# One W1 chunk three steps later, the last block's halves ahead of an exponential, x1 turned in heads 2 and 3, and the last output rows in two halves

## The diff under test

Chunk 4 of W1 moves from step 23 to step 26. For the last block of layer 0 the subtraction and the exponential of pair 4 (`less_max(4)`, `exp_e(4)`) move behind the block's halves. The first turn of x1 moves from pair 23 to 34, the second from 36 to 37. The output is stored in five parts, the last 128 rows as two halves of 208 columns, in two banks. `spread` turns only the 32 valid columns in its last tile.

```diff
-W1_STEPS = [*range(19, 24), *range(27, 37), 40]
+W1_STEPS = [*range(19, 23), *range(26, 37), 40]
...
-X1T_AT = [PAIRS + 10, 2 * PAIRS + 10, 3 * PAIRS + 7, 3 * PAIRS + 10]
+X1T_AT = [2 * PAIRS + 8, 2 * PAIRS + 11, 3 * PAIRS + 7, 3 * PAIRS + 10]
+OUT_PARTS = [*((n, 0, OWN) for n in range(KT - 1)), (KT - 1, 0, OWN // 2), (KT - 1, OWN // 2, OWN)]
...
-        def out_bank(n):
-            return o_ps[:, n, 0:OWN] if n < 3 else z_ps[:, 0, 0:OWN]
+        def out_bank(c):
+            n, i0, i1 = OUT_PARTS[c]
+            return o_ps[:, n, 0:OWN] if c < 3 else z_ps[:, c - 3, 0:i1 - i0]
...  # sync
-                for n in range(KT):
-                    sp.wait_ge(out_sb, n + 1)
-                    sp.dma_start(out[n * P:(n + 1) * P, :], x1_t[:, n]).then_inc(out_st, 16)
+                for c, (n, i0, i1) in enumerate(OUT_PARTS):
+                    sp.wait_ge(out_sb, c + 1)
+                    sp.dma_start(out[n * P:(n + 1) * P, i0:i1], x1_t[:, n, i0:i1]).then_inc(out_st, 16)
...  # vector
-                    if s == E_STEP + 8:
-                        less_max(4)
                 block_low(NB - 1)
+                less_max(4)
                 weigh(3)
...  # scalar
-                    if s == E_STEP + 9:
-                        exp_e(4)
                 block_high(NB - 1)
+                exp_e(4)
                 rectify(4)
...  # tensor: spread
-                        mm = nc.tensor.transpose(bank[:, t * P:(t + 1) * P], columns[:, t:t + 1].broadcast_to((P, P)),
-                                                 ident[:])
+                        rows = P if t < OT - 1 else LAST_OWN
+                        mm = nc.tensor.transpose(bank[:, t * P:t * P + rows],
+                                                 columns[0:rows, t:t + 1].broadcast_to((rows, P)),
+                                                 ident[0:rows, 0:rows])
...  # tensor: out_product(c, heads), and the adding of x1 on vector, go by OUT_PARTS in the same way
-                                mm = nc.tensor.matmul(out_bank(n), w1_16[h][:, k, ws, n * P:(n + 1) * P],
-                                                      zh16[h][:, zs, k], start=h == 0 and k == 0 and m == 0,
+                                mm = nc.tensor.matmul(out_bank(c), w1_16[h][:, k, ws, n * P:(n + 1) * P],
+                                                      zh16[h][:, zs, k, i0:i1], start=h == 0 and k == 0 and m == 0,
```

More of the change, by code:

```diff
@@ L652, in _ @@
                                  ).then_inc(w1s_in[c % W1S_RING], 16)
-                for n in range(KT):
-                    sp.wait_ge(out_sb, n + 1)
-                    sp.dma_start(out[n * P:(n + 1) * P, :], x1_t[:, n]).then_inc(out_st, 16)
-                sp.wait_ge(out_st, 16 * KT)
+                for c, (n, i0, i1) in enumerate(OUT_PARTS):
+                    sp.wait_ge(out_sb, c + 1)
+                    sp.dma_start(out[n * P:(n + 1) * P, i0:i1], x1_t[:, n, i0:i1]).then_inc(out_st, 16)
+                sp.wait_ge(out_st, 16 * len(OUT_PARTS))
             @block.gpsimd
@@ L1276, in _ @@
                 dve.wait_ge(x1t_done, KT)
[L1277 to L1280, removed]
+                for c, (n, i0, i1) in enumerate(OUT_PARTS):
+                    dve.wait_ge(out_ps, c + 1)
+                    nc.vector.scalar_tensor_tensor(out=x1_t[:, n, i0:i1], in0=out_bank(c), scalar=ocoef[:],
+                                                   in1=x1_t[:, n, i0:i1], op0=ALU.mult, op1=ALU.add
+                                                   ).then_inc(out_sb, 1)
             @block.scalar
@@ L1850, in _, with out_product @@
                         spread(o_ps[:, 0], cc3[:, 3]).then_inc(c_bank, 1)
-                def out_product(n, heads):
+                def out_product(c, heads):
+                    n, i0, i1 = OUT_PARTS[c]
                     for h in heads:
@@ L1865, in _ @@
                 row_sums(H - 1)
-                for n in range(1, KT):
-                    if n == KT - 1:
+                for c in range(1, len(OUT_PARTS)):
+                    if c == KT - 1:
                         pe.wait_ge(z_norm, H * KT)
-                    out_product(n, range(H - 1))
+                    out_product(c, range(H - 1))
                 pe.wait_ge(z_lo, H * KT)
-                for n in range(KT):
-                    out_product(n, [H - 1]).then_inc(out_ps, 1)
+                for c in range(len(OUT_PARTS)):
+                    out_product(c, [H - 1]).then_inc(out_ps, 1)
 def kernel(x, adj, L0_gnn_W, L0_gnn_b, L1_gnn_W, L1_gnn_a):
```

## The computation

```python
# layer 0: x is (3327, 512), adj is 0/1 with about 1% ones, W0 is (512, 512)
h = maximum(layernorm(x), 0)
A = (adj != 0);  deg = sum(A, axis=0)
x = x + (A @ (h @ W0 + b0)) / deg[:, None]
# layer 1: 4 heads, W1 is (512, 4*512); att adds adj itself to the scores
h = maximum(layernorm(x), 0)
ht = (h @ W1) split in 4 heads
e = leaky_relu(src[:, :, None] + dst[:, None, :], 0.01) + adj
x = x + mean over heads of softmax(e) @ ht
```

## Baseline

| what | value |
|---|---|
| time, median of 3 runs | 653.73 us (653.33 to 655.95) |
| span of the profiled execution, slowest core | 650.6 us (all cores 648.4 to 650.6) |
| TensorE busy | 640.5 us, 98% |
| VectorE busy | 467.2 us, 72% |
| ScalarE busy | 357.7 us, 55% |
| VectorE busy, 430 to 480 us | 49.80 of 50 us |
| granted TensorE clock | 1.00 in all slices |

### Its profile

The page is one execution under the profiler, slowest core; times in us unless marked ns, Lnnn a source line. Parts: engine busy times, 40 slices in busy tenths (PEclk is TensorE's granted clock), DMA queues, the critical chain, the costliest instruction groups (busy, mean ns, idle before and its releaser), DMA issues.

```text
span 650.6 us, 9551 instructions; the slowest of 8 cores (648.4 to 650.6 us)
## 1 busy us (share of the span) xinstructions
PE 640.5 (98%) x3544; PEld 329.8 (51%) x3544; DVE 467.2 (72%) x827; ACT 357.7 (55%) x769; POOL 99.3 (15%) x127
## 2 busy tenths in 40 slices
PE   8999999999999999999999999999999999999998
PEld 3344444444444444444445865555555555555554
DVE  6897697778766245655736878899999897698041
ACT  5886995655685542424251747566577464654010
POOL 3645252233355110000000000000000000000000
PEclk9999999999999999999999999999999999999999
DMA  8997579999799420854462564002120000000001
GB/s 246 322 310 239 177 200 308 271 268 313 235 298 291 129 82 1 191 147 114 113 112 83 136 193 115 1 1 64 49 66 1 1 1 1 0 2 1 1 0 53
DMA packets 69567, 83.57 MB, mean 128 GB/s; under 512 B 30480, under 2 KB 37648, under 8 KB 69520
## 3 DMA queue, kind: packets, MB, share of 16 engines
q1 hardware_dynamic: 69520, 82.95, 44.8%
HBM read 75.27 MB, written 0.85 MB: 117 GB/s over the span
## 4 chain that ended last, share of the span: by engine, by line
PE 69%; DVE 14%; DMA 6%; ACT 6%; issue 3%; SPq 2%; POOL 0%; DVEq 0%; ACTq 0%; POOLq 0%
PE z_ps L1556 29%; PE z_ps L1754 24%; PE o_ps L1637 9%; PE o_ps L1857 4%; DMA m_reg<-adjT_in 4%; DVE m_reg L1014 3%; ACT junk L1305 3%; DVE h_reg L1020 2%; DMA s_reg<-adjT_in 2%; DVE m_reg L1038 2%; PE z_ps L1857 1%; DVE m_reg L1214 1%; SPq L541 1%; SPq L547 1%; ACT s_reg L1290 1%
## 5 line engine op out<-in xcount | busy, mean ns | idle before, releaser
L1754 PE MATMUL z_ps<-h_reg,x_reg 128*128 128x416 f16 x1248 | 222.0, 339 | 0.1
L1754 PEld LDWEIGHTS z_ps<-h_reg,x_reg 128*128 128x128 f16 x1248 | 121.4, 98 | 97.3 <-issue 1.2
L1556 PE MATMUL z_ps<-x_reg,h_reg 128*128 128x512 fp8e4 x592 | 131.0, 379 | 1.2 <-DVE m_reg L844 1.2
L1556 PE MATMUL z_ps<-m_reg,h_reg 128*128 128x512 fp8e4 (+1 forms) x528 | 95.1, 337 | 1.2 <-POOL h_reg L705 1.2
L1556 PEld LDWEIGHTS z_ps<-x_reg,h_reg 128*128 128x128 f16 x592 | 57.4, 98 | 69.6 <-DVE x_reg L756 1.4
L1407 ACT ACTIVATE h_reg<-m_reg 128x832 f16<-128x832 f32 x52 | 46.6, 895 | 51.2 <-PE z_ps L1754 34.6
L1637 PE MATMUL o_ps<-m_reg 128*128 128x512 f16 x312 | 71.2, 379 | 0.7 <-DVE m_reg L844 0.7
L1398 ACT ACTIVATE m_reg<-o_ps,dot_junk 128x416 f32<-128x416 f32 x104 | 66.5, 690 | 6.7 <-PE o_ps L1678 3.4
L1556 PEld LDWEIGHTS z_ps<-m_reg,h_reg 128*128 128x128 f16 x528 | 50.3, 98 | 38.3 <-issue 2.1
L1020 DVE TENSOR_TENSOR h_reg<-m_reg,h_reg 128x832 f16<-128x832 f32 x52 | 53.0, 1019 | 10.4 <-ACT h_reg L1407 9.7
L720 POOL TENSOR_TENSOR m_reg<-m_reg 128x416 f32<-128x416 f32 x4 | 5.1, 1287 | 361.5 <-DVE m_reg L1038 361.5
(11 more groups left out here) (210 smaller groups left out, 767.1 us busy)
## 6 DMA issues: line engine op xcount, KB each, us to landing
m_reg<-adjT_in SPq DMA_DIRECT2D x48, 512.0 KB, 10.2
s_reg<-adjT_in SPq DMA_DIRECT2D x30, 512.0 KB, 9.9
s_reg<-W_in SPq DMA_DIRECT2D x36, 256.0 KB, 9.4
s_reg<-x_in SPq DMA_DIRECT2D x26, 256.0 KB, 3.9
x_reg<-x_in SPq DMA_DIRECT2D x12, 512.0 KB, 13.6
h_reg<-adjT_in SPq DMA_DIRECT2D x10, 416.0 KB, 5.0
x_reg<-a_in SPq DMA_DIRECT2D x4, 512.0 KB, 8.9
m_reg<-adjT_in SPq DMA_DIRECT2D x7, 256.0 KB, 4.4
```

The lines of the kernel that those rows point to most:

```text
L1556: mm = nc.tensor.matmul(z_ps[:, k, 0:width(n)], h0[:, 2 * p + u, s, k * P:(k + 1) * P], a_buf(g)[:, u, 0:width(n)], start=p == 0 and u == ...
L1754: mm = nc.tensor.matmul(z_ps[:, k, 0:OWN], h1[:, 2 * p + u, hs, k * P:(k + 1) * P], hl_ring[:, q % HL_RING, ps, u], start=q in starts and ...
```

## Measured

The edit cost 0.57% of the run time.

The changed kernel takes 657.29 us (656.48 to 657.89, 6 runs), beside 653.28 us for the kernel before: the ratio is 1.0057, with a 95% interval of 1.0045 to 1.007. It is slower by about 4 us, outside the predicted range.

What follows compares the result with a forecast made beforehand. The prediction took TensorE, busy for 640.5 of 650.6 us, to bound the kernel. Its terms, -0.7 - 0.66 - 0.3 + 0.5 - 0.4 = -1.6 us, gave 652.2 us, with a range of 650.6 to 654.2.

Steps and rivals of the forecast that it cites:

- The first turn of x1: Head 1, moved from ahead of to behind the point where TensorE picks up VectorE's chain: predicted to cost 0.5 us.
- the second turn of x1: Turn moved from pair 36 to 37: predicted to change nothing.
- The second gap: TensorE's 0.66 us gap before the last projection, from an exponential ahead of the high halves: predicted to close wholly, every core.
- The shorter spreads: Spreads on TensorE, four before head 1: predicted to save an estimated 0.08 us each, 0.3 us.
- The end: Last addition on half the columns, about 0.4 instead of 0.65 us, and store perhaps 0.2 us sooner: predicted gain 0.4 us.
- The first gap: TensorE's 1.18 us gap at 118.04 us, next block awaiting low halves: predicted 0.7 us gain with the chunk moved.

## Review

### Why the prediction was wrong

The forecast was 652.2 us, slightly faster, with a range up to 654.2; the measured time was 657.29 us against 653.28 before. The main cause is the second turn of x1, moved from pair 36 to 37, of which the prediction said that it "changes nothing". That step failed: the moved turn made TensorE wait 3.07 us and then run at a lower clock. With the turn put back to pair 36 the changed kernel takes 652.7 us, no different from the kernel before, and the kernel before with this one turn moved to 37 takes 658.26 us.

The mechanism has three links, each a matter of an engine's program order. TensorE handles pairs 37 and 38 as one unit (`weighted_last`), so a turn that is due at 37 is issued only behind both, 48 matmuls later than one due at 36. ScalarE copies the turn out at pair 39, in program order ahead of the emptying of head 2's banks; ScalarE idled 8.04 us for the turn. And head 3's first pair on TensorE needs these banks at that moment: 3.07 us of wait. With the copy alone moved behind the banks, and the turn left where it was, the kernel took 652.75 us. The prediction gave no reason for its zero. It priced a turn only as work of TensorE (0.5 us for the first one), and not by who reads it and what stands behind the reader.

The wait brought a second cost, of which the prediction had nothing. In the profiled execution, after the idle time the granted clock averaged 0.72 over 5 us on core 1, and six of eight cores took 61.2 to 61.6 us for a stretch that took 59.9 us on the two others. With 12 matmuls put into the wait, and ScalarE as late as ever, every core kept its full clock and the kernel took 655.29 us, 2.0 us less than the changed one. Of the 657.29 - 652.7 = 4.6 us between the changed kernel and the one with the turn put back, 2.0 us are thus the clock's and 2.6 us the wait's. The stretch that holds the wait is 3.1 us longer; where the other 0.5 us went stays open. The Trainium skill (TensorE: Matmul & The Clock Gate, Part 1: The HAM clock gate) puts the array at 1.2 GHz when idle and at 2.4 GHz when busy. The trace agrees, with averages between half and full behind the idle time and 1.00 where it was filled.

The other points, by stretches of the timelines (from a turn at about 116 us to the last projection, from there to the row sums of the four heads, and to the end):

- The second gap, ahead of the last projection (0.66 us, to close wholly): right. The projection starts 0.40 us behind the first of the scores (377.22 to 377.62), and no wait is left. The stretch to it is 0.65 us shorter, and 0.82 us with the spreads written as before; the trace shows a gap about 0.16 us short of what they cost, as a core with a gap of 1.18 us at 118 us took 1.34 us longer.
- The shorter spreads, groups of four transposes of which the last was cut to its 32 valid rows (four groups, a gain of 0.08 us each, 0.3 us): wrong in sign and count. There are six, one in the last block and five up to the first row sum. The stretches up to the first row sum hold 0.17 + 0.90 us more with the 32-row tile, and the next one gives 0.34 back, since VectorE sets the time in it; 0.73 us net. A spread of three 128-row transposes and a 32-row one took 0.59 us and of four 128-row ones 0.44 us. The predicted 0.08 us is what 96 of 512 columns of such a spread would take, as if the time went by the columns alone, though in the kernel before a turn of x1, with the same 32-row tile, took 0.60 us from its start to the next matmul. The Trainium skill (TensorEngine Tiling (Array Packing), Key Properties) says that "Changing tiling mode (not just tile) drains the TensorE". By that rule the fourth, smaller transpose is the dear one. The trace agrees: TensorE's weight load stands idle for 0.17 us ahead of the 32-row tile, and not at all with four whole tiles; that this idle time is the drain no run here shows.
- The first turn of x1 (0.5 us lost behind the point in head 1 where VectorE releases TensorE): right in mechanism, 0.1 us short in size. With the turn put back ahead of the point the stretches behind it were 0.61 us shorter, about the turn's whole length of 0.60 us, and the wait of 0.8 us at the point was gone.
- The end (a gain of 0.4 us): right in size. From the last row sum to the core's end 31.39 us became 31.02 us (in the mean of all cores 31.3 became 31.0); the last addition takes 0.43 us on 208 columns instead of 0.65. From the start of that addition to the end it is about 0.5 us less, so the store gives some 0.25 us, and TensorE's products in two halves take 0.1 us more, which the prediction had at nothing.
- The first gap (a gain of 0.7 us on the slowest core, from a chunk of W1 that VectorE no longer handles ahead of the low halves): right about VectorE, but the gap stays. In every core record with the gap VectorE had first waited 2.2 to 3.9 us for a loaded piece of adj. From the conversion of that piece to the first low half it took 8.35 us on core 1 of the kernel before and 7.73 to 7.74 us on the six cores with the gap and the chunk moved, so 0.61 us less; there VectorE then waits 1.28 us for ScalarE's first high half. Of the 48 core records with the chunk moved six show the gap, with 0.2 to 1.6 us, and of the 16 with it at its old step three, with 0.8 to 1.2 us. That the profiled execution of the changed kernel shows none is the luck of its loads: there VectorE had the piece by 107.4 us on every core, and in the records with the gap at 108.7 us or later. What the move alone does to the kernel's time was not tried. Two of the 48 records have a gap of 0.4 and 1.0 us at about 174 us, where none of the 16 has one; that is too few to charge it to the chunk.

Without the second turn and the first gap the measured terms are -0.82, +0.73, +0.61 and -0.37 us, which is +0.15. The kernel with the second turn put back takes 0.9994 (0.9983 to 1.0005) of the time before, in which a term of this size doesn't show. So the rest of the change would not have brought the forecast 1.6 us, though its time of 652.7 us lies near the forecast 652.2.

### What to carry to other kernels

When a result of one engine is moved later, follow the engine that reads it: in program order everything behind the reader moves too, and the wait shows up at whatever that work feeds, here the banks of the next head. Read the place of an item from the code that issues it, since a loop that handles two steps as one makes "one pair later" two. On a full TensorE a single idle stretch of 3 us may be followed by some microseconds at a lower clock, so it costs more than its length (here 1.3 to 1.7 us more on the six cores where the clock fell).

### What the runs showed that was not expected

- One idle stretch of 3.07 us was enough for the lower clock on six of eight cores (averages of 0.72 to 0.87 between 560 and 565 us), full again in the window from 565 us on; cores 2 and 6 had the same wait and kept 1.00. With 2.77 us of matmuls put into it and 0.37 us of wait left, none fell. Nor did any fall behind a gap of 1.58 us at 118 us.
- The transpose of a 32-row tile behind three of 128 rows makes the group of four longer than a fourth full one does: 0.59 against 0.44 us.
- A turn on TensorE in front of a point where VectorE sets the time was free; behind it, it cost its full 0.6 us.
